# Experts of layer 1 taken two tiles at a time in a routed two-layer kernel

### What is the reference?

```python
def _L1_ffn_ref(x, centroids, expert_biases, Ws_up, Ws_down, W_up, W_down):
    TOP_K = 8
    ...
    aff = xf @ centroids.T
    _, idx = jax.lax.top_k(aff + expert_biases, TOP_K)
    sel = jnp.take_along_axis(aff, idx, axis=1)
    w = jax.nn.sigmoid(sel)
    w = w / (jnp.sum(w, axis=-1, keepdims=True) + 1e-08)
    cw = jnp.zeros((T, E), dtype=x.dtype).at[jnp.arange(T)[:, None], idx].add(w)
    h = jax.nn.silu(jnp.einsum('td,edf->etf', xf, W_up))      # W_up 64 x 256 x 128
    y = jnp.einsum('etf,efd->etd', h, W_down)                 # W_down 64 x 128 x 256
    routed = jnp.einsum('etd,te->td', y, cw)
    return (shared + routed).reshape(B, S, D)
```

### What was edited?

Every step of the stage takes two tiles: one PSUM bank for both transposes, one copy of x^T, one bank for both ups and one silu, one bank for both downs. w_now has four buffers in place of two, the bank of the downs four in place of two, and x1T and h1T hold pairs. Transposes run two pairs ahead of the ups and downs two pairs behind. ScalarE writes the results of the even pairs and VectorE those of the odd ones. The ring of eight slots of g1 and of y1, the loads and the 192 scatters remain.

```diff
-        x1T, w_now, h1T = q(2, KC, P), q(2, KC, F1), q(4, P)
+        x1T, w_now, h1T = q(2, 2 * KC, P), q(4, KC, F1), q(4, 2, P)
...
                 if j >= RING:
-                    sp.wait_ge(S("x1T_ps"), nth("x1T_ps", j - RING + 1))
+                    sp.wait_ge(S("x1T_ps"), nth("x1T_ps", (j - RING) // 2 + 1))
                     sp.wait_ge(S("w_col"), nth("w_col", j - RING + 1))
...
+            def x1_T(i):
+                for j in (2 * i, 2 * i + 1):
+                    k, a = j % RING, j % 2
+                    pe.wait_ge(S(f"x1_in{k}"), nth(f"x1_in{k}", 16 * (j // RING + 1)))
+                    for c in range(KC):
+                        last = pe.transpose(bank(i % 2)[:, (KC * a + c) * P:(KC * a + c + 1) * P], g1[:, k, c * P:(c + 1) * P], ident[:, :])
+                last.then_inc(S("x1T_ps"), 1)
...
+            def up1(i):
+                pe.wait_ge(S("x1T"), nth("x1T", i + 1))
+                pe.wait_ge(S("w_now"), nth("w_now", 2 * i + 2))
+                if i >= 2:
+                    pe.wait_ge(S("h1T"), nth("h1T", i - 1))
+                for a in range(2):
+                    for c in range(KC):
+                        last = pe.matmul(bank(2 + i % 2)[:, a * P:(a + 1) * P], w_now[:, (2 * i + a) % 4, c, :], x1T[:, i % 2, KC * a + c, :], start=(c == 0), stop=(c == KC - 1))
+                last.then_inc(S("up1_ps"), 1)
+
+            def down1(i, e):
+                pe.wait_ge(S("h1T"), nth("h1T", i + 1))
+                if i >= 4:
+                    pe.wait_ge(S(f"y1_{i % 2}"), nth(f"y1_{i % 2}", scaled(2 * (i - 4) + 1)))
+                for a in range(2):
+                    last = pe.matmul(bank(4 + i % 4)[:, a * D:(a + 1) * D], h1T[:, i % 4, a, :], w_dn1[:, bass.ts(e[a], 1), :], start=True, stop=True)
+                last.then_inc(S("dn1_ps"), 1)
...
-            for j in range(NX1 + 2):
...
+            for i in range(PAIRS1 + 2):
+                if (2 * i + 2) % HELD == 0 and i + 1 < PAIRS1:
+                    e += experts(2 * i + 2)
+                if i < PAIRS1:
+                    up1(i)
+                if i + 2 < PAIRS1:
+                    x1_T(i + 2)
+                if i >= 2:
+                    down1(i - 2, e[2 * i - 4:2 * i - 2])
...
+                act.activation(x1T[:, i % 2].rearrange("p c n -> p (c n)"), bank(i % 2), ACT.Copy).then_inc(S("x1T"), 1)
...
+                act.activation(h1T[:, i % 4].rearrange("p a n -> p (a n)"), bank(2 + i % 2)[:, 0:2 * P], ACT.Silu).then_inc(S("h1T"), 1)
...
+            for i in range(PAIRS1 + 2):
+                if i < PAIRS1:
+                    silu1(i)
+                if i + 2 < PAIRS1:
+                    x1_T(i + 2)
+                if i >= 2 and i % 2 == 0:
+                    out_x1(2 * (i - 2))
+                    out_x1(2 * (i - 2) + 1)
...
             weights_up(0, e[0])
+            weights_up(1, e[1])
+            for i in range(PAIRS1 + 3):
+                for j in (2 * i, 2 * i + 1):
+                    if j < NX1:
+                        places(j, e[j])
+                if (2 * i + 2) % HELD == 0 and i + 1 < PAIRS1:
+                    e += experts(2 * i + 2)
+                if i + 1 < PAIRS1:
+                    weights_up(2 * i + 2, e[2 * i + 2])
+                    weights_up(2 * i + 3, e[2 * i + 3])
+                if i >= 3 and i % 2 == 0:
+                    out_x1(2 * (i - 3))
+                    out_x1(2 * (i - 3) + 1)
...
-                pool.wait_ge(S(f"y1_{j % 2}"), nth(f"y1_{j % 2}", j // 2 + 1))
+                pool.wait_ge(S(f"y1_{j // 2 % 2}"), nth(f"y1_{j // 2 % 2}", scaled(j)))
```

### Where does the old version spend its time?

How to read it: one execution, slowest core, us unless ns; L and a number is a source line. 1 busy time by engine, 2 the same in 40 slices (tenths; PEclk the granted TensorE clock), 3 DMA queues, 4 the chain that set the end, 5 groups by cost and what they waited for, 6 DMA issues and landing times.

```text
span 995.5 us, 21301 instructions
## 1 busy us (share of the span) xinstructions
PE 836.3 (84%) x6100; PEld 717.5 (72%) x6100; DVE 559.4 (56%) x1926; ACT 394.8 (40%) x1376; POOL 409.0 (41%) x467
## 2 busy tenths in 40 slices
PE   5899999899999998899999999953999998898400
PEld 4788887689999997677777777633988887887300
DVE  3666666512121213578888787742766666665288
ACT  1222222321111114656556566502766656565200
POOL 3100000131111002136666666563777777777600
PEclk9799999789999998799999999975999999999755
DMA  8123223579999991993322332238888888888397
GB/s 264 61 87 112 87 98 112 199 227 329 335 333 329 320 313 42 275 318 114 116 107 104 110 113 96 104 121 291 261 260 266 263 254 255 269 254 262 119 422 317
DMA packets 126048, 207.00 MB, mean 208 GB/s; under 512 B 13440, under 2 KB 101376, under 8 KB 123904
## 3 DMA queue, kind: packets, MB, share of 16 engines
q1 hardware_dynamic: 101824, 145.01, 45.2%
q0 software_dynamic: 19712, 56.65, 15.6%
q10 hardware_dynamic: 4416, 4.20, 1.3%
HBM read 134.50 MB, written 71.30 MB: 207 GB/s over the span
## 4 chain that ended last, share of the span: by engine, by line
PE 47%; DVE 17%; issue 10%; DMA 10%; POOL 10%; ACT 5%; DVEq 1%; SPq 1%; POOLq 0%; ACTq 0%
PE PS L725 10%; POOL routed L1836 8%; DMA routed<-Q,idx_y 6%; PE PS L735 5%; PE PS L598 4%; DVE R L1702 4%; PE PS L616 3%; PE PS L967 3%; PE PS L960 3%; PE PS L847 3%; PE PS L800 3%; ACT R L1138 2%; DMA R<-in_down 2%; DVE R L1476 2%; PE PS L576 2%
## 5 line engine op out<-in xcount | busy, mean ns | idle before, releaser
L1836 POOL DMA_INDIRECT routed<-Q,idx_y x192 | 187.3, 975 | 73.5 <-issue 46.0
L1793 POOL DMA_INDIRECT queue<-Q,slot x128 | 125.6, 981 | 77.4 <-DVE nmax L1470 49.6
L960 PEld LDWEIGHTS PS<-Q 128*128 128x128 f32 x768 | 116.7, 195 | 24.8 <-issue 9.4
L1138 ACT ACTIVATE R<-PS,nmax 128x154 f32<-128x154 f32 x256 | 108.4, 547 | 63.7 <-DVE nmax L1470 63.7
L960 PE MATMUL PS<-Q 128*128 128x128 f32 x768 | 120.4, 280 | 9.8 <-issue 5.7
L967 PE MATMUL PS<-R,Q 128*128 x384 | 118.5, 390 | 7.8 <-DVE Q L1674 5.8
L725 PEld LDWEIGHTS PS<-R 128*128 128x128 f32 x1024 | 121.0, 194 | 5.0 <-issue 2.5
L725 PE MATMUL PS<-R 128*128 128x128 f32 x1024 | 121.8, 278 | 2.1 <-ACT R L1100 1.1
L1665 DVE COPY Q<-R 128x256 f32 x192 | 59.3, 309 | 53.8 <-PE PS L960 34.5
L945 PE MATMUL PS<-ident,Q 128*128 128x128 f32 x384 | 74.9, 278 | 14.5 <-DMA Q<-queue 14.5
L1203 ACT ACTIVATE Q<-PS 128x256 f32<-128x256 f32 x192 | 73.9, 385 | 24.1 <-PE PS L945 23.6
(11 more groups left out here) (269 smaller groups left out, 1574.5 us busy)
## 6 DMA issues: line engine op xcount, KB each, us to landing
Q<-queue SPq DMA_DIRECT2D x192, 192.0 KB
R<-in_gate_up SPq DMA_DIRECT2D x32, 1024.0 KB, 6.7
R<-in_down SPq DMA_DIRECT2D x32, 512.0 KB, 8.6
R<-routed SPq DMA_DIRECT2D x16, 1024.0 KB, 18.1
queue<-pads SPq DMA_DIRECT2D x16, 768.0 KB, 3.6
R<-in_W_up SPq DMA_DIRECT2D x16, 512.0 KB, 7.3
R<-in_W_down SPq DMA_DIRECT2D x8, 1024.0 KB, 11.7
routed<-R SPq DMA_DIRECT2D x32, 128.0 KB
```

The source lines that it names most:

```text
L960: i = pe.matmul(bank(2 + p)[:, 0:P], w_now[:, p, c, :], x1T[:, p, c, :], start=(c == 0), stop=(c == KC - 1))
L1138: i = act.activation(prob[:, g % 2].rearrange("p (k h) -> p h k", h=HG)[:, h, :], src, ACT.Exp, bias=nmax2[:, g % 2, h:h + 1], accum_out=d ...
L1793: pool.indirect_dma_start(out=queue1, out_offset=bass.IndirectOffsetOnAxis(ap=slot1[:, t * TOP1 + k:t * TOP1 + k + 1], axis=0), in_=pay[:, ...
L1836: pool.indirect_dma_start(out=routed1, out_offset=bass.IndirectOffsetOnAxis(ap=idx_y[:, a:a + 1], axis=0), in_=y1[:, k], in_offset=None).t ...
```

### How fast was the old version?

| | |
|---|---|
| time, median of 3 | 999.63 us (996.99 to 1003.04) |
| profiled execution | 997.28 us, span 995.5 us |
| last rows put into the queue (GpSimd) | 679.64 us |
| first tile's transposes | 688.83 us |
| first scatter of the experts | 695.84 us |
| 720 to 760 us, busy of 40 us | PE 37.14, DVE 25.91, ACT 26.38, POOL 30.30; DMA share 0.84 |
| TensorE's granted clock | 0.81 in 680 to 720 us, 1.00 in 720 to 760 us |
| ScalarE, VectorE waiting for a scatter to land, 672 to 945 us | 27.1 us, 36.3 us |
| final sums | 940 to 995 us, TensorE idle |

### Faster or slower?

The edit hardly moved the run time (+0.37%).

The changed kernel takes 1004.02 us (median of 35 runs, 1000.21 to 1006.97) against 1000.00 us of the kernel before in the same rounds: ratio 1.0037, 95% interval 1.0028 to 1.0047, or 2.8 to 4.7 us more. The profiled execution after took 1004.45 us with a span of 1002.6 us.

A forecast was written before the change was run, and what follows sets the result against it. The prediction took GpSimd's 192 scatters, 1.27 us a tile, to set the pace, with only the first scatter moving: 999.6 us before plus 2.8 us of added TensorE work gives 1002.4 us, range 999 to 1006 us.

The forecast's parts named there:

- the likeliest case given: Whole kernel: time within 0.5% of the kernel before, chance 0.79; faster by over 0.5% had 0.03, slower by over 0.5% 0.18.
- 182 scatters of 1.27 us with nothing lost: GpSimd in the expert stage: scatters from 695.84 to 927.62 us, 231.8 us, follow without loss and set the pace.
- None of the saved work lies on the path: ScalarE: halving copies of x^T and silus spares time and semaphore waits, but the 192 scatters stay, each as long.
- The extra is 2.8 us: TensorE before the first scatter: pairs in place of single tiles add 5 x 0.21 + 3 x 0.44 + 0.44 = 2.8 us.
- they were to keep up: Loads of x at the stage's start: those for the fifth pair should just about keep up; no extra time was given.
- If it falls where the clock is already up: Stage's start on TensorE: condition for 2.8 us extra; at the lower clock of the first microseconds, about twice that.
- Pairs coarsen the rings, and GpSimd starves: ScalarE or VectorE blocked two tiles on landed scatters: 0.2 us a pair over 96 pairs, 19 us, 1019 us; one in ten.

### Why was the prediction right?

The time came out at 1004.0 us, in the range of 999 to 1006 us and within 0.5%, the likeliest case given; 1002.4 us was forecast, so 1.6 us low. Of that, 0.4 us is the kernel before, which came out at 1000.0 us in place of 999.6 us; the change was forecast at +2.8 us and measured at +3.7 us.

**Main cause.** GpSimd paces the expert stage with its 192 scatters, before and after: the 191 distances between their starts take 244.52 us before and 244.69 us after. What moves is the first scatter, which comes 10.46 us after the first transposes in place of 7.01 us. This stretch, the fill, grew by 3.45 us because TensorE now does whole pairs ahead of the first scatter and waits for their rows, and that is the measured cost (3.7 us, interval 2.8 to 4.7 us). The prediction had the pace as 182 scatters of 1.27 us with nothing lost; the trace has 181 distances of 1.28 us in that stretch, a miscount that changes nothing, as the pace is the same in both kernels.

**"None of the saved work lies on the path": right.** Copies and silus on ScalarE took 127 us before and 94.5 us after; its waits for landed scatters grew by 46.7 us meanwhile. With every silu done twice, 35 us more, the ratio to the kernel before was 1.0046 (1.0025 to 1.0066) beside 1.0037 for the change, and the scatters kept their distances. In the Trainium skill, "Perfetto Trace Analysis", section "Optimizing Scalar/DVE Operations", grouping operations is said to help throughput "if the engine is saturated"; the trace agrees so far that ScalarE, busy 25.1 of 40 us before (760 to 800 us), was not saturated, and nothing was gained.

**"The extra is 2.8 us": the term that was too small.** It was worked out as five transposes, three ups and a down more, at full clock. Measured are 3.45 us. The term that is missing is a wait on the loads: they were to keep up, but TensorE waited 0.75 us for the second pair already, since two pairs of transposes now stand ahead of the first ups, and the rows of the third and fourth tile are needed sooner. The sum of both is 3.55 us. No run changed the loads, and in the other kernels with the same start TensorE stood for rows between 0.33 us and 1.19 us of its first six, so that the sum comes so close is in part luck.

**"If it falls where the clock is already up": right here, with luck.** The clock was at 0.50 in the first six microseconds of either kernel, and rose about 6.4 us after the first transposes before and 6.5 us after; all the work up to the first down of the kernel before, and that down, ran at 1.2 GHz, and the added work ran after the rise. The stretches of the kernel before, TensorE's busy time first and the clock third from the end:

```profile
688.83:694.83 6.00, 6.00 (x24) 5.25 (x25) 2.26 (x14) 3.92 (x9) 0.00 (x0) 0.50 0.91 290
694.83:697.83 3.00, 3.00 (x23) 2.88 (x22) 1.34 (x7) 2.09 (x6) 1.69 (x2) 0.94 0.55 182
```

In three other kernels with the changed kernel's instructions on TensorE up to there, the rise came 7.5 to 8.2 us after the first transposes. By an estimate from these times, an execution of the changed kernel with so late a rise would be 0.5 to 0.8 us slower.

**"Pairs coarsen the rings, and GpSimd starves", one chance in ten: not in the changed kernel.** After its first scatter GpSimd never waited over 0.3 us, its own gap. It starved in another kernel and in another way. With transposes only one pair ahead and no lookahead of the downs, the distances grew by 12.2 us, and the kernel was 12.9 us slower than the one before. There the profile shows no wait of ScalarE or VectorE for a landed scatter; in the main they waited for TensorE. A pair took 2.59 us on it against the 2.56 us of two scatters, and seven stalls of TensorE and VectorE, 32 us apart, reached GpSimd and hold 9.0 of the 12.2 us. The lookahead, whose fill is the cost of the change, is also what covers such stalls.

**Depth or pairing.** With the downs three pairs behind in place of two the fill grew by 2.4 us more and the time to 6.5 us over the kernel before: more depth costs more. With single tiles and the downs six tiles behind the fill grew by 2.82 us in the trace, so depth lengthens it without pairs; the time of that kernel, +1.1 us (-0.6 to 2.8), leaves open whether all of it is paid. But depth is not all. Pairs with transposes one pair ahead and downs one pair behind have the old depth in tiles, and their fill was 10.75 us: TensorE waited twice 0.69 us for a copy of x^T, and its clock rose only about 9.7 us after the first transposes. So what the first scatter waits for differs from form to form; shown is that it comes later in every form that keeps the pace. No form of the pairs was found that has the old fill and the old distances at once.

### What carries over to other kernels?

Find the engine whose instructions follow each other at one fixed distance, and count them: a change that leaves the count and the distance can only move the first of them or what follows the last. Counting lookahead in larger units makes the fill longer by the work of those units, so a pipeline whose pace is set elsewhere, as here, pays for batching and gets nothing. Before shortening the lookahead, compare what a step then takes with the pacing engine's distance, and look for stalls that the lookahead has covered: a step of 2.59 us against 2.56 us left no room, and of the 12.2 us lost, 9.0 us came from seven stalls of a kind that costs nothing with the lookahead.

### What did the runs show of the hardware?

**The distance of scatters.** GpSimd's indirect scatters followed each other at 1.28 us (0.97 us and a gap of 0.30 us in most), 191 distances in 244.5 to 245.4 us, in all seven kernels that kept it supplied.

**The rise of the clock.** After 14.2 to 14.5 us in which TensorE waited for the first rows, its granted clock was 0.50, 1.2 GHz, for the first six microseconds in every kernel. It rose at different times. The rise is read from the granted clock in slices of half a microsecond, and both columns count from the first transposes:

| kernel | TensorE busy in the first 6 us | clock rises after about, us |
|---|---|---|
| before, downs 6 behind | 6.00 | 6.3 |
| before | 6.00 | 6.4 |
| changed | 5.25 | 6.5 |
| 1 ahead, downs 0 behind | 5.26 | 7.0 |
| silu twice | 5.67 | 7.5 |
| downs 1 behind | 5.28 | 8.1 |
| downs 3 behind | 4.81 | 8.2 |
| 1 ahead, downs 1 behind | 4.63 | 9.7 |

In the Trainium skill, "TensorE: Matmul & The Clock Gate", section "What's actually happening", the clock is set by how busy TensorE has been recently. The ends of the table agree: the two kernels with 6.00 us rose first, the two with 4.81 and 4.63 us last. Between them the busy time does not tell when the clock rises: with 5.25 us it rose after 6.5 us and with 5.28 us after 8.1 us, though the changed kernel, the one with silu twice and those with downs one and three pairs behind give TensorE the same instructions up to there. So taking work out of a start can leave it as long as it was: the kernel with one pair ahead and downs one behind needed 10.75 us to its first scatter where the changed one needed 10.46 us.
